# Routing a mixture of experts in two parts: four blocks gathered after 13 of 16 images

## Chip, core and metric

The kernel runs on one core of a Trainium2 chip. The metric is the device time of one execution in microseconds (us). TensorE (PE) has a granted clock of 1.2 or 2.4 GHz; the views give it as a share of full speed (0.50 or 1.00).

## What is computed

A small vision-language layer in float32, cut to what matters (B = 16 images, T = 114 tokens each: one class token, 36 patches, 77 text tokens; width E = 256):

```python
h = concat([cls + patches(x), txt]) + ...          # (16, 114, 256)
h = h + attention(layernorm(h))                    # 16 heads, causal, per image
xf = layernorm(h).reshape(-1, 256)                 # 1824 tokens
probs = softmax(xf @ gate_w); e = argmax(probs)    # 8 experts, top 1
out = h + probs[e] * (gelu(xf @ w1[e] + b1[e]) @ w2[e] + b2[e])
```

Every token goes to exactly one expert, and an expert's hidden width is 1024.

## The kernel before

**Attention.** One image is one tile of 114 rows. A software pipeline of steps `s` runs over the images: in step `s` the scores, softmax and probability transposes of image `s` (`f`), the output projection, residual and second layer norm of image `s-1` (`b`), and the expert logits of image `s-2` (`r`). So two steps, 16 and 17, follow that only finish images 14 and 15. VectorE (DVE) takes the largest score per head, subtracts it and copies a quarter of the transposed probabilities; ScalarE (ACT) exponentiates and copies the rest; GpSimd (POOL) does the two layer-norm roots. SyncE (SP) stores each finished row (norm and residual) to `token_rows` in DRAM (L425).

**Routing.** When the logits are there, DVE chooses the expert of each token (L1176 to L1193), PE counts ranks of tokens within their expert (L858 to L862, and L981, L982 for the last image), and DVE turns counts into blocks of 128 slots: each expert gets ceil(count / 128) blocks, 22 blocks in all at most (`NBLK`). From each token's slot DVE builds one-hot rows `in_slot` (L1322) and `in_blk` (L1316), POOL and DVE tag them (L355), and PE multiplies the two (L989, `tell`) to learn which token sits in which slot, and with which weight. DVE writes `from_row` (L1335), POOL gathers blocks with an indirect DMA (`load_block`, L558).

**Experts.** For each block `k`: PE transposes it (`block_T`, L1007), multiplies by w1 (`hidden`, 16 float32 matmuls of 128x128, L1022), ACT applies gelu (L732), and PE multiplies by w2 (`down`, L1035). `down` uses three fp32r matmuls on upper and lower parts for each chunk; the parts are made by ACT (`upper_w2`, L720) and DVE (`split_act`, L1363 and L1365; `lower_w2`, L1371). The last block alone uses plain float32 matmuls (`down_whole`, 8 of 128x256, L1046) on a copy of its w2. `turn(k)` is `hidden(k+1)`, `block_T(k+2)`, `down(k)`. DVE adds bias, weight and residual (`finish_block`, L1381 and L1384) and POOL scatters the rows (L566). SP loads w1 of each block into a ring of four (L438), from `blk_ex`, the expert of each block; w2 of all experts is loaded during the first attention steps (L419). DVE and ACT read an expert's number from `blk_ex` into a register (`value_load`) and address w2 by it; PE does not.

All order is written out by hand: each engine has one instruction stream, and semaphores are the only ties between them.

## Time and profile before

| | |
|---|---|
| time, three runs | 397.17 us median (396.31 to 399.38) |
| the profiled execution | 395.84 us, its span 393.9 us |
| PE busy | 347.4 us (88%) |
| DVE busy | 296.0 us (75%) |
| ACT busy | 196.5 us (50%) |
| POOL busy | 107.6 us (27%) |
| mean granted PE clock | 0.957 |

The page gives busy time by engine, the span in 40 slices and the chain of work that ended last. Times of other views count from the start of the span; a row of the timeline or the chain begins with start and length in us. The share of busy PE is a mean over stages: the attention runs from about 48 to 205 us, the expert blocks from about 236 to 386 us, and between the two PE is nearly idle.

### The profile page before, as it was taken

Reading aid. Unit: us, or ns where it says so; the run is one execution under the profiler, and the core shown is the slowest. Engines: PE = TensorE matmul, PEld = TensorE weight load, DVE = VectorE, ACT = ScalarE, POOL = GpSimd, SP = SyncE. Lnnn points to the kernel's source line nnn. Section 1 sums busy time; section 2 is a strip of 40 time slices with the busy share of each in tenths; the row PEclk is TensorE's granted clock in tenths of the full one; section 3 lists DMA queues with packets and bytes.
Section 4 is the critical chain, followed back from the end, with each engine's and each line's share of the span. In section 5 each row is a group of like instructions: output and inputs, shape, how many; then the busy total and the mean of one; then the engine's idle time right before and its main releaser. Section 6 shows DMA issues by size and latency. Waiting matters only on the chain.

```text
span 393.9 us, 9614 instructions
## 1 busy us (share of the span) xinstructions
PE 347.4 (88%) x3339; PEld 302.5 (77%) x3339; DVE 296.0 (75%) x552; ACT 196.5 (50%) x474; POOL 107.6 (27%) x176
## 2 busy tenths in 40 slices
PE   4979898889999999999965029999999999999992
PEld 2657666778788877788744019999999999999991
DVE  1964788888888888888885915687878788787880
ACT  1562255555555555555542013565757565665640
POOL 4541523322222222210000240142424243425221
PEclk9999999999999999999996557999999999999998
DMA  6472159910000000000004098566666575754100
GB/s 180 142 250 61 32 182 349 345 50 26 25 24 24 24 24 24 24 24 25 28 25 134 18 315 316 196 216 204 224 198 229 185 260 161 254 166 149 54 0 0
DMA packets 24998, 50.88 MB, mean 129 GB/s; under 512 B 2207, under 2 KB 15240, under 8 KB 24848
## 3 DMA queue, kind: packets, MB, share of 16 engines
q1 hardware_dynamic: 21351, 42.15, 32.6%
q0 software_dynamic: 2816, 7.64, 5.8%
q10 hardware_dynamic: 808, 0.79, 0.6%
q8 instruction: 13, 0.21, 0.2%
q14 instruction: 10, 0.07, 0.1%
HBM read 44.37 MB, written 7.21 MB: 131 GB/s over the span
## 4 chain that ended last, share of the span: by engine, by line
PE 73%; DVE 12%; DMA 4%; ACT 3%; issue 3%; POOL 3%; SPq 1%; DVEq 0%; POOLq 0%; ACTq 0%
PE bank L1022 19%; PE bank L1035 15%; PE bank L881 5%; PE bank L835 5%; PE bank L847 4%; PE bank L960 4%; PE bank L910 4%; DMA work<-token_rows,from_row 3%; PE bank L967 3%; PE bank L922 3%; ACT experts L608 3%; DVE w_ring L1215 2%; PE bank L841 2%; DVE smax L1208 2%; PE bank L755 2%
## 5 line engine op out<-in xcount | busy, mean ns | idle before, releaser
L1022 PE MATMUL bank<-work,w_ring 128*128 128x128 f32 x704 | 84.1, 279 | 0.0
L1022 PEld LDWEIGHTS bank<-work,w_ring 128*128 128x128 f32 x704 | 82.6, 196 | 0.0
L720 ACT ACTIVATE w_up<-experts 128x1024 fp32r x42 | 42.1, 1050 | 49.6 <-PE bank L1035 40.1
L732 ACT ACTIVATE work<-bank,b1T 128x128 f32<-128x128 f32 x176 | 49.8, 365 | 25.3 <-PE bank L1022 25.3
L680 ACT ACTIVATE w_ring<-w_ring 114x456 f32<-114x456 f32 x64 | 36.3, 582 | 33.5 <-DVE w_ring L1215 33.3
L1371 DVE TENSOR_TENSOR w_low<-experts,w_up 128x1024 fp32r<-128x1024 f32 x42 | 49.4, 1218 | 0.7 <-issue 0.6
L1035 PE MATMUL bank<-w_up,act_up 128*128 128x256 f32 x168 | 49.3, 293 | 0.0
L558 POOL DMA_INDIRECT work<-token_rows,from_row x22 | 23.2, 1055 | 95.2 <-DVE work L1384 91.0
L1035 PE MATMUL bank<-w_up,act_low 128*128 128x256 f32 x168 | 47.5, 282 | 0.0
L1035 PE MATMUL bank<-w_low,act_up 128*128 128x256 f32 x168 | 47.4, 282 | 0.0
L1208 DVE TENSOR_REDUCE smax<-bank 114x4 f32<-114x456 f32 x64 | 38.6, 623 | 3.5 <-PE bank L910 3.3
L488 POOL TENSOR_TENSOR rs<-mv,eps 114x1 f32<-114x1 f32 (+2 forms) x23 | 4.4, 191 | 133.8 <-DVE mv L1264 100.8
L1215 DVE TENSOR_TENSOR w_ring<-bank,smax 114x456 f32<-114x456 f32 x64 | 38.4, 620 | 0.0
L1363 DVE CAST act_up<-work 128x1024 fp32r<-128x1024 f32 x21 | 14.6, 696 | 26.7 <-PE bank L1035 23.3
L881 PE MATMUL bank<-ident,w_ring 114*114 114x114 f32 x256 | 32.2, 265 | 2.1 <-ACT w_ring L680 1.9
L566 POOL DMA_INDIRECT out_dram<-work,to_row x22 | 28.4, 1290 | 18.8 <-DVE work L1384 13.3
L1035 PEld LDWEIGHTS bank<-w_low,act_up 128*128 128x128 f32 x168 | 32.1, 191 | 0.0
L1035 PEld LDWEIGHTS bank<-w_up,act_up 128*128 128x128 f32 x168 | 32.0, 191 | 0.0
L1035 PEld LDWEIGHTS bank<-w_up,act_low 128*128 128x128 f32 x168 | 32.1, 191 | 0.0
L835 PE MATMUL bank<-work,attn_w 128*128 128x114 f32 x256 | 31.4, 276 | 0.6 <-ACT work L635 0.6
L835 PEld LDWEIGHTS bank<-work,attn_w 128*128 128x128 f32 x256 | 29.8, 192 | 1.4 <-issue 1.4
L881 PEld LDWEIGHTS bank<-ident,w_ring 114*114 114x114 f32 x256 | 26.4, 138 | 4.5 <-ACT w_ring L680 4.1
(163 smaller groups left out, 595.9 us busy)
## 6 DMA issues: line engine op xcount, KB each, us to landing
w_ring<-in_L_ffn_w_dram SPq DMA_DIRECT2D x22, 1024.0 KB, 5.0
experts<-in_L_ffn_w_dram SPq DMA_DIRECT2D x8, 1024.0 KB, 12.4
token_rows<-work SPq DMA_DIRECT2D x16, 228.0 KB
experts<-in_x_dram SPq DMA_DIRECT2D x3, 576.0 KB, 6.9
rows_room<-in_txt_dram SPq DMA_DIRECT2D x1, 1232.0 KB
attn_w<-in_L_ffn_b_dram SPq DMA_DIRECT2D x1, 1024.0 KB, 6.3
experts<-in_L_tok_W_proj_dram ACTq DMA_DIRECT2D x2, 384.0 KB, 5.7
experts<-in_L_attn_w_attn_dram SPq DMA_DIRECT2D x1, 768.0 KB, 4.5
```

The costliest lines, as they stand in the source:

```text
L558: pool.indirect_dma_start(out=blk_in[:, k % RING, :], out_offset=None, in_=token_rows[:, :], in_offset=bass.IndirectOffsetOnAxis(ap=from_r ...
L566: pool.indirect_dma_start(out=out_rows, out_offset=bass.IndirectOffsetOnAxis(ap=to_row[:, k:k + 1].bitcast(U32), axis=0), in_=blk_out[:, k ...
L680: act.activation(probs[:, g, :, :], probs[:, g, :, :], ACT.Exp, scale=float(DK) ** -0.5)\
L720: act.activation(w2_up[:, part, :], w2_sb[:, bass.ds(e, 1), part, :], ACT.Copy)\
L732: ins = act.activation(actT[:, par, c, :], bank[2 * par + c // 4][:, c % 4 * 128:(c % 4 + 1) * 128], ACT.Gelu, bias=b1T[:, bass.ds(e * FC ...
L835: ins = pe.matmul(A[:, m * T:(m + 1) * T], w_attnT[:, k, m * 128:(m + 1) * 128], xnT[:, par, k, :], start=(k == 0), stop=(k == EC - 1))
L881: ins = pe.transpose(bank[2 + g][0:T, i * T:(i + 1) * T], probs[:, g, i, :], ident[0:T, 0:T])
L1022: ins = pe.matmul(bank[2 * par + n][:, j * 128:(j + 1) * 128], w1_now[:, slot, c, f * 128:(f + 1) * 128], blkT[:, par, c, :], start=(c == ...
L1035: ins = pe.matmul(bank[4 + par][:, 0:E], a[:, c, :], w[:, c, :], start=(c == 0 and n == 0), stop=(c == FC - 1 and n == 2))
L1208: dve.tensor_reduce(smax[:, g, :], bank[2 + g][0:T, 0:HG * T].rearrange("p (h t) -> p h t", h=HG), AX.X, ALU.max).then_inc(max_done, 1)
L1215: dve.tensor_tensor(probs[:, g, :, :], bank[2 + g][0:T, 0:HG * T].rearrange("p (h t) -> p h t", h=HG), smax[:, g, :].unsqueeze(2).to_broad ...
L1371: dve.tensor_tensor(w2_low[:, part, :], w2_sb[:, bass.ds(e, 1), part, :], w2_up[:, part, :].bitcast(F32), ALU.subtract).then_inc(w2_split, 1)
```

## The change

The number of slots is bounded: after 13 images (`FIRST`) 1482 tokens are routed, and 8 experts can leave at most 8 x 127 of them in unfilled blocks, so at least four blocks (`EARLY`) are full whatever the data.

- Logits of images 0 to 12 are chosen from by DVE in step 14; in step 15 PE counts ranks for them, ACT copies the ranks, and DVE finds the four full blocks, between its softmax operations of image 15 and after them. PE's `tell` for the four blocks stands in step 15 ahead of the row sums and the value product of image 15, behind a wait for `tokens_tagged`. ACT takes over one copy of probabilities in that step (`copy_pT(2)`).
- In step 16 DVE reads the tokens of the four blocks, POOL gathers the first two before the layer-norm root of image 15, SP loads two w1 blocks early, and DVE computes the weights. Step 17 is gone: the transposes and logits of image 15 stand between the first expert matmuls.
- Images 13 to 15 and all tokens that did not fit into the four blocks are routed in a second part, whose DVE chain and PE matmuls (`late_ranks`, two `tell`) stand between the pieces of blocks 0 to 3. Those tokens go to 18 blocks (`LATE`); 22 blocks run in all, as before.
- Blocks 0 to 3 use `down_whole` on `w2_sb` itself, addressed by a register of PE; the last block does too, so its copy of w2 by DVE is gone. `down` of blocks 4 to 20 is as before.
- `probs`, `probsT`, `blk_in`, `actT` and the one-hot arrays move to other places in memory, so that early blocks and the last images do not share space.

The diff, cut to its core (the helper functions of the routing are the old statements, one function each, with `link` counting a result and `linked` waiting for all that were counted):

```diff
+    FIRST = 13
+    SECOND = B - FIRST
+    EARLY = -(-(FIRST * T - X * (SLOT - 1)) // SLOT)
+    LATE = NBLK - EARLY
+    FULLS = FIRST * T // SLOT
...
+            def load_w1(k):
...
+            loop_by(2, sp, B - 2, keep)
+            sp.wait_ge(blk_ex_done, 1)
+            load_w1(0)
+            load_w1(1)
+            keep(B - 2, (B - 2) % 2)
+            keep(B - 1, (B - 1) % 2)
+            sp.wait_ge(ld_blk[1], 16)
+            sp.wait_ge(pv_ps, B)
+            load_w1(2)
+            sp.wait_ge(proj_ps, B)
+            sp.dma_start(b2_bc, b2.partition_broadcast(128)).then_inc(ld_b2, 16)
+            load_w1(3)
+            sp.wait_ge(blk_ex_done, 2)
+            for k in range(EARLY, NBLK):
+                load_w1(k)
...
+                if isinstance(s, int) and s == B:
+
+                    for image in range(2):
+                        pool.wait_ge(st_x2[image], 16 * ((FIRST + 1 - image) // 2))
+                    pool.wait_ge(from_row_done, 1)
+                    load_block(0)
+                    load_block(1)
...
+            load_block(2)
+            load_block(3)
+            pool.wait_ge(to_row_done, 1)
+            store_block(0)
...
+            pool.wait_ge(from_row_done, 2)
+            load_block(RING)
...
+            def keep_ranks():
+                act.wait_ge(early_ranks_ps, 1)
+                act.activation(count1[:, :], A[0:T, FIRST * X:(FIRST + 1) * X], ACT.Copy).then_inc(ranks_kept, 1)
+                act.activation(ranks[:, 0:FIRST, :], A[0:T, 0:FIRST * X].rearrange("p (b x) -> p b x", x=X),
+                               ACT.Copy).then_inc(ranks_kept, 1)
...
+                if isinstance(s, int) and s == FIRST + 2:
+                    exp_logits(0, 0, FIRST)
+                    keep_ranks()
...
+            expert(0, 0, split=False)
+            copy_x2T(B - 1)
+            expert(1, 1, split=False)
+            exp_logits(1, FIRST, B)
+            expert(2, 0, split=False)
+            expert(3, 1, split=False)
...
+                pe.matmul(A[0:T, 0:(FIRST + 1) * X], before[:, :], picks[:, 0:(FIRST + 1) * X], start=True, stop=False)
+                for d in range(1, FIRST + 1):
+                    ins = pe.matmul(A[0:T, d * X:(FIRST + 1) * X], ones_bf[:, :], picks[:, 0:(FIRST + 1 - d) * X],
+                                    start=False, stop=(d == FIRST))
+                ins.then_inc(early_ranks_ps, 1)
...
+                    if n is None:
+                        pe.wait_ge(tokens_tagged, 1)
+                        tell(V[:, 0:2 * EARLY], tagged1, FIRST, 0, 2).then_inc(tokens_ps, 1)
...
+            def whole_expert(k):
+                return pe.value_load(blk_ex[0:1, k:k + 1], min_val=0, max_val=X - 1)
+
+            def down_whole(k, par, e, half):
+
+                if half == 0 and not early(k, 2):
+                    pe.wait_ge(y_biased, k - 1)
+                pe.wait_ge(gelu_done, 2 * k + half + 1)
+                for c in range(half * FC // 2, (half + 1) * FC // 2):
+                    ins = pe.matmul(bank[4 + par][:, 0:E], actT[:, par, c, :], w2_sb[:, bass.ds(e, 1), c, :],
                                     start=(c == 0), stop=(c == FC - 1))
-                ins.then_inc(y_ps, 1)
-
...
+            pe.wait_ge(ranks_kept, 2)
             block_T(0, 0)
             block_T(1, 1)
             hidden(0, 0)
-            loop_by(RING, pe, NBLK - 2, turn)
+            normed_T(B - 1, (B - 1) % 2)
+            pe.wait_ge(weights_tagged, 1)
+            tell(bank[5][:, 0:PIECES * EARLY], tagged1, FIRST, 2, 2 + PIECES).then_inc(weights_ps, 1)
+            hidden(1, 1, [0])
+            find_logits(B - 1)
+            hidden(1, 1, [1])
+            block_T(2, 2)
+            pe.wait_ge(blk_ex_done, 1)
+            for e in range(X):
+                pe.wait_ge(ld_w2[e], 16)
+            e = whole_expert(0)
+            down_whole(0, 0, e, 0)
+            late_ranks()
+            down_whole(0, 0, e, 1)
+            hidden(2, 2)
+            block_T(3, 3)
+            e = whole_expert(1)
+            pe.wait_ge(early_weights, 1)
+            down_whole(1, 1, e, 0)
+            pe.wait_ge(tokens_tagged, 2)
+            tell(OX[:, TELLS:TELLS + 2 * LATE], tagged2, B, 0, 2).then_inc(tokens_ps, 1)
+            down_whole(1, 1, e, 1)
+            hidden(3, 3)
+            e = whole_expert(2)
+            down_whole(2, 0, e, 0)
+            block_T(4, 0)
+            down_whole(2, 0, e, 1)
+            hidden(4, 0)
+            pe.wait_ge(weights_tagged, 2)
+            tell(OX[:, TELLS + 2 * LATE:TELLS + (2 + PIECES) * LATE], tagged2, B, 2, 2 + PIECES)\
+                .then_inc(weights_ps, 1)
+            block_T(5, 1)
+            e = whole_expert(3)
+            down_whole(3, 1, e, 0)
+            down_whole(3, 1, e, 1)
+            with pe.Fori(1, (NBLK - 2) // RING) as i:
+                for n in range(RING):
+                    turn(RING * i + n, n)
             turn(NBLK - 2, 0, more=False)
-            down_whole(NBLK - 1, 1)
+            pe.wait_ge(blk_ex_done, 2)
+            e = whole_expert(NBLK - 1)
+            down_whole(NBLK - 1, 1, e, 0)
+            down_whole(NBLK - 1, 1, e, 1)
...
+                if ending:
+                    dve.wait_ge(tokens_ps, 1)
+                    read_tokens(V, 0, EARLY)
...
+                    if routing:
+                        compare_counts()
                     largest(2)
+                    if routing:
+                        sum_full()
                     subtract_largest(1)
+                    if routing:
+                        end_full()
                     largest(3)
+                    if routing:
+                        cap_full()
                     subtract_largest(2)
+                    if routing:
+                        compare_blocks(EARLY, early_end[0:1, 1:])
+                        early_slots()
                     subtract_largest(3)
+                    if routing:
+                        count_ends(EARLY)
+                        find_left_over()
+                        keep_experts(0, EARLY)
...
+                if ending:
+                    dve.wait_ge(l_exp, 1)
+                    sum_exps(first_part)
+                    weight_piece(first_part, 0)
...
+                if routing:
+                    sum_slots(FIRST)
+                    whole_slots(FIRST)
+                    part_slots(FIRST)
+                    cast_slots(FIRST)
+                    find_blocks(in_blk1, FIRST, 0, EARLY)
+                    find_slots(0, FIRST)
+                    tag(tagged1, in_blk1, 0, 2).then_inc(tokens_tagged, 1)
...
+            first = {}
+            copy_block(0, 0)
+            ln2_norm(B - 1, (B - 1) % 2)
+            copy_block(1, 1)
+            dve.tensor_scalar(to_row[:, 0:EARLY], token_of[:, 0:EARLY], float(-T), None, ALU.add)\
+               .then_inc(to_row_done, 1)
+
+            link(dve.tensor_scalar(away[:, :], pos_f[:, 0:FIRST], float(EARLY * SLOT), float(AWAY),
+                                   ALU.is_lt, ALU.mult))
+            dve.wait_ge(weights_ps, 1)
+            read_weights(bank[5][:, 0:PIECES * EARLY], 0, EARLY).then_inc(early_weights, 1)
+
+            keep_logits(B - 1)
...
+            choose(FIRST, B)
+            copy_block(2, 0)
...
+            dve.wait_ge(rank_ps, 1)
+            then(dve.tensor_tensor(count[:, :], count1[:, :], late[:, SECOND, :], ALU.add),
+                 dve.tensor_tensor(ranks[:, FIRST:, :], late[:, 0:SECOND, :],
+                                   count1[:, :].unsqueeze(1).to_broadcast([T, SECOND, X]), ALU.add))
...
+            find_blocks(in_blk2, B, EARLY, LATE)
+            find_slots(FIRST, B)
+            tag(tagged2, in_blk2, 0, 2).then_inc(tokens_tagged, 1)
+
+            dve.wait_ge(blk_ex_done, 2)
+            dve.wait_ge(early_weights, 1)
+            dve.wait_ge(ld_b2, 16)
+            finish_block(0, 0, expert_of((0, 0), first))
+            copy_block(3, 1)
+            dve.wait_ge(tokens_ps, 2)
+            read_tokens(OX[:, TELLS:], EARLY, LATE)
+            finish_block(1, 1, expert_of((0, 1), first))
+            dve.wait_ge(l_exp, 2)
+            sum_exps(second_part)
+            for n in range(PIECES):
+                weight_piece(second_part, n)
+                if n < PIECES - 1:
+                    rest_of_weight(second_part, n)
+            tag(tagged2, in_blk2, 2, 2 + PIECES).then_inc(weights_tagged, 1)
+            copy_block(4, 0)
+            late_blocks = slice(EARLY, NBLK)
+            then(dve.tensor_scalar(vacant[:, late_blocks], token_of[:, late_blocks], float(T), float(NOBODY),
+                                   ALU.is_lt, ALU.mult))
+            then(dve.tensor_tensor(vacant[:, late_blocks], vacant[:, late_blocks], token_of[:, late_blocks], ALU.add))
+            dve.tensor_scalar(to_row[:, late_blocks], vacant[:, late_blocks], float(-T), None, ALU.add)\
+               .then_inc(to_row_done, 1)
+            finish_block(2, 2, expert_of((0, 2), first))
+            dve.wait_ge(weights_ps, 2)
+            then(read_weights(OX[:, TELLS + 2 * LATE:TELLS + (2 + PIECES) * LATE], EARLY, LATE))
+            copy_block(5, 1)
...
```

## Rows read from the trace of the kernel before

**Rows 1.** The page: its first line, the span and the instructions.
```profile
span 393.9 us, 9614 instructions
```

**Rows 2.** Busy time by stretch: length, PE, PEld, DVE, ACT, POOL, PE clock, DMA share, GB/s.
```profile
217.00:226.00 9.00, 0.95 (x16) 0.70 (x16) 8.52 (x26) 0.14 (x1) 2.28 (x1) 0.50 0.03 14
```

**Rows 3.** Chain that ended last, last image to first block: start, length, what.
```profile
204.47 1.02 PE bank L960 x16
...
207.63 1.12 PE bank L922 x4
...
216.49 0.29 DVE count L1294
...
220.68 3.44 DVE work L1322 x2
...
226.42 7.82 DMA work<-token_rows,from_row
...
235.74 0.66 PE bank L1007 x2
236.40 9.14 PE bank L1022 x64
```

**Rows 4.** The same chain in the expert blocks.
```profile
265.81 2.87 PE bank L1035 x24
268.68 3.57 PE bank L1022 x32
...
382.83 3.47 PE bank L1046 x16
```

**Rows 5.** Timeline of DVE in step 15: start, length, line, operation.
```profile
197.80 1.17 DVE L1208 TENSOR_REDUCE smax<-bank 114x4 f32<-114x456 f32 x2 [0.47 <-PE bank L910]
...
202.43 0.41 DVE L1250 TENSOR_TENSOR work<-bank,rows_room 114x256 f32<-114x256 f32 x1
...
205.06 0.41 DVE L1272 TENSOR_SCALAR work<-work,mv,rs 114x256 f32<-114x256 f32 x1 [0.93 <-POOL rs L490]
205.51 1.58 DVE L1222 RECIPROCAL work<-bank 128x228 f32<-128x228 f32 x1
```

**Rows 6.** Groups by line and shape: busy us, mean ns, idle before.
```profile
L1322 DVE TENSOR_TENSOR work<-slot_f,slot_no 114x1024 bf16<-114x1024 bf16 x2 | 3.5, 1804 | 0.0
...
L712 ACT ACT_TABLE_LOAD x1 | 1.3, 1283 | 0.0
L355 DVE TENSOR_TENSOR work<-in_blk,tags 114x1056 bf16<-114x1056 bf16 x1 | 1.3, 1251 | 0.0
...
L1309 DVE TENSOR_TENSOR slot_of<-slot_of,chosen 114x128 f32<-114x128 f32 x1 | 0.3, 291 | 0.0
...
L1303 DVE TENSOR_TENSOR start<-blk_end,nblk 114x8 f32<-114x8 f32 x1 | 0.2, 166 | 0.0
```

**Rows 7.** Busy time by microsecond where the PE clock falls and rises.
```profile
209.00:210.00 1.00, 0.60 (x4) 0.56 (x4) 0.64 (x2) 0.35 (x1) 0.00 (x0) 0.87 0.00 0
...
240.00:241.00 1.00, 1.00 (x9) 1.00 (x8) 0.00 (x0) 1.00 (x4) 0.00 (x0) 0.77 1.02 418
```

**Rows 8.** DMA issues of gathers, at 226 to 236 and 240 to 340: median landing.
```profile
work<-token_rows,from_row POOLq DMA_INDIRECT x4, 8.1
...
work<-token_rows,from_row POOLq DMA_INDIRECT x13, 3.7
```

**Rows 9.** Timeline of PE's small matmuls, the first at full clock.
```profile
200.28 0.47 PE L930 MATMUL bank<-gate_sb,work 128*114 128x8 f32 x4
...
213.93 1.57 PE L860 MATMUL bank<-chosen_bf,ones_bf 114*114 114x120 bf16 x15
...
226.66 1.06 PE L989 MATMUL bank<-work 114*128 114x66 bf16 x16 [2.00 <-DVE work L355]
```

**Rows 10.** Register work of DVE's and ACT's queues: ns min/median/max, first and last start.
```profile
L1356 DVEq TENSOR_LOAD <-blk_ex x27: 299/306/558, 236.5 to 379.4; - x27
...
L732 ACTq FUSED_REGOPS  x176: 46/46/46, 239.8 to 380.3; - x176
```

More of the change, by code:

```diff
@@ L348, in attention_steps @@
                 step(2 * i + 1, 1)
-            for s in range(B - 2, B + 2):
+            for s in range(B - 2, B + 1):
                 step(s, s % 2)
-        def tag(eng, first, last):
-            shape = [T, B, last - first, NBLK]
-            return eng.tensor_tensor(tagged[:, :, first:last, :], in_blk[:, :, :].unsqueeze(2).to_broadcast(shape),
-                                     tags[:, :, first:last].unsqueeze(3).to_broadcast(shape), ALU.mult)
         def entry(n):
@@ L736, in expert @@
                         ins.then_inc(gelu_done, 1)
-                if not early(k, 1) and not last:
+                if split:
                     act.wait_ge(y_ps, k)
                     upper_w2(k, e)
+            expert(0, 0, split=False)
[4 more added lines that the diff above has]
+            expert(3, 1, split=False)
+            act.wait_ge(blk_ex_done, 2)
             for e in range(X):
                 act.wait_ge(ld_w2[e], 16)
-            loop_by(2, act, NBLK - 1, expert)
-            expert(NBLK - 1, 1, last=True)
+            with act.Fori(EARLY // 2, NBLK // 2 - 1) as i:
+                expert(2 * i, 0)
+                expert(2 * i + 1, 1)
+            expert(NBLK - 2, 0)
+            expert(NBLK - 1, 1, split=False)
         @block.tensor
@@ new lines, in tell, with normed_T @@
+            def tell(out, tagged, images, first, last):
+                for b in range(images):
+                    ins = pe.matmul(out, in_slot[:, b, :], tagged[:, b, first:last, :].rearrange("p f k -> p (f k)"),
+                                    start=(b == 0), stop=(b == images - 1))
+                return ins
+            def normed_T(r, par):
+                pe.wait_ge(x2n_ready, r + 1)
+                for k in range(EC):
+                    ins = pe.transpose(OX[:, k * T:(k + 1) * T], x2[:, par, k * 128:(k + 1) * 128],
+                                       ident[0:T, 0:T])
+                ins.then_inc(x2T_ps, 1)
@@ L865, in _, with find_logits @@
+            def find_logits(r):
+                pe.wait_ge(x2T_copied, r + 1)
+                for k in range(EC):
+                    ins = pe.matmul(OX[0:T, LOGITS:LOGITS + X], x2T[:, k, :], gate_sb[:, k, :],
+                                    start=(k == 0), stop=(k == EC - 1))
+                ins.then_inc(logit_ps, 1)
             norm_T(0, 0)
@@ L925, in attention @@
                 if r is not None:
[L926 to L932 removed]
+                    find_logits(r)
                 if f is not None:
@@ new lines, in _ @@
+            compare_blocks(LATE, late_end[0:1, :])
+            link(dve.scalar_tensor_tensor(out=slot_of[:, :, :], in0=start[:, :].unsqueeze(1).to_broadcast([T, B, X]),
+                                          scalar=float(SLOT), in1=ranks[:, :, :], op0=ALU.mult, op1=ALU.add))
+            count_ends(LATE)
+            own_slots(B)
+            keep_experts(EARLY, LATE)
+            sum_slots(B)
+            linked()
+            link(dve.tensor_tensor(pos_f[:, 0:FIRST], pos_f[:, 0:FIRST], away[:, :], ALU.add))
@@ L1408, in _ @@
-            split_act(0, 0)
-            copy_block(2, 0)
-            for k in range(1, RING):
-                turn(0, k, k, first)
             with dve.Fori(1, (NBLK - 2) // RING) as i:
```

485 lines of the change are left out of this document (268 added, 217 removed).

## Prediction

> **What bounds the kernel.** I read the page first: the span is 393.9 us [rows 1] in an execution of 395.84 us, so 1.9 us lie around the span. This execution is 0.3% below the median of 397.17; I sum against it and shift the result by that ratio. Then I read the busy time by stretch. From 217 to 226 us PE is busy 0.95 of 9 us while DVE is busy 8.52 [rows 2]: DVE's routing chain alone sets the time there. Then the chain that ended last: the row sums of image 15 start at 204.47, the matmuls of blocks 0 and 1 at 236.40 [rows 3]. So 31.9 us pass between the last full attention work and the first expert work. In them stand the tail of image 15, the count at 216.49, the building of `in_slot` (3.44 us) and a gather of 7.82 us [rows 3]. After that PE sets the pace: one turn is 2.87 (`down`) + 3.57 (`hidden`) plus a block's transposes [rows 4]. Work taken out of the 31.9 us is worth its full length; work added to PE behind it costs its full length.
>
> **Part one, steps 14 and 15.** DVE gets the choosing of 13 images in step 14. An operation of 114x128 takes 0.29, one of 114x8 takes 0.17 [rows 6]; three of some 0.28 stand ahead of the copy that PE waits for, and the other four fit into DVE's wait for POOL's root (0.93 in the pattern of [rows 5]). I take +0.9 us for step 14. In step 15 the first maximum starts at 197.80 and the residual at 202.43, 4.63 later [rows 5]; with the delay they are at 198.7 and 203.3. Nine inserted operations (0.17 to 0.28 each, some overlapping) add 1.5: residual at 204.8. The ranks that they need are 14 small matmuls on PE, at most 14/15 of 1.57 us [rows 9], in a step in which PE no longer projects a next image; ACT's two copies of them end before DVE asks. Behind the residual come 0.41 + 0.28 + 0.43 + 0.28 + 0.33 (residual, left-over slots, statistics, own slots, logits and moments), then six small operations (some 1.2), the block match (0.2), 1664 columns of `in_slot` at 1.72 us per 1024 (half of 3.44, [rows 3]) = 2.8, and the tag of 104 columns (0.25 by 1251 ns for 1056 and a floor of 0.17, [rows 6]). That is 6.2, so `tokens_tagged` comes at 211.0. The 13 matmuls of `tell` cost 13/16 of 1.06 [rows 9] = 0.9: 211.9. From here two chains run side by side. The gather: three DVE operations (0.6), POOL's issue at 212.8, landing 3.7 later at 216.5 when no w1 loads are ahead of it, 8.1 when four are [rows 8]. Only two w1 loads are ahead, issued at about 205.5, so I take 3.7. Image 15: sums 1.0 to 1.6, reciprocal 1.58 [rows 5], product 0.4, projection 1.12 [rows 3], residual, block 0's transpose, DVE's statistics and weights (some 1.9), a copy (0.43), block 1's transpose 0.66 [rows 3]. That adds up to 219.8 to 220.9; the image, not the gather, ends last. **`hidden(0)` starts at 220.5 instead of 236.4, 15.9 us earlier.** The price is that image 15's sums, at 204.47 before, wait until 212 for the routing; PE stands from about 207 to 211.
>
> **Blocks 0 to 3 with part two between them.** Before, block 3's `down` ends at 268.68, where the next `hidden` starts [rows 4]. After, PE does until the same point:
> - five `hidden`: 5 x 3.57 = 17.9 [rows 4];
> - four whole products: 4 x 3.47 = 13.9, where four split ones took 4 x 2.87 = 11.5 [rows 4]; PE pays 2.4 us more so that ACT and DVE need not split;
> - four `block_T` and `normed_T` at half of 0.66 [rows 3]: 1.7; logits 0.5; `late_ranks` 4/15 of 1.57 = 0.3 to 0.4 [rows 9];
> - 45 matmuls of three `tell`: 3.0 by the row at half clock, 1.5 if they scale with the clock [rows 9]; I take 2.2;
> - the clock: the first two `hidden` took 9.14 where 2 x 3.57 = 7.14 are due [rows 3, 4], 2.0 lost, and the clock returned near 240.5, while they ran [rows 7]. PE stands in step 15 too, so I take the same 2.0;
> - four register loads on PE. The trace has none on PE; DVE's take 0.31 and some register work [rows 10], about 0.6 in all. Below, 0 (hidden behind queued matmuls); above, 4 x 0.6 = 2.4. Each stands behind a product or `hidden`, so I take half, 1.2;
> - short waits: 1.0.
>
> The sum is 40.8, rounded to 40.5 for what overlaps: 220.5 + 40.5 = 261.0, **7.7 us ahead of 268.68**. So of 15.9 gained, about half goes back into PE work that part two and the unsplit products bring.
>
> The Trainium skill (Perfetto Trace Analysis, Sequencer Loop) says that a sequencer pushes engine instructions into a queue and goes on; no run here shows it for a load on PE. By it the four loads would be free and the sum 1.2 us lower.
>
> What must hide: DVE's second chain, from the ranks to the tagged rows. Before, the count starts at 216.49 and `in_slot` at 220.68 [rows 3]: 4.2 us. To this I add `late_end` and the pushed slots (0.17 each), three operations for the experts of blocks (0.7), `in_slot` for 3 images (0.65) and a tag of 576 columns (0.7), together 6.6. PE has meanwhile half a product, `hidden(2)`, a transpose and half a product: 1.74 + 3.57 + 0.33 + 1.74 = 7.4. It fits with 0.8 to spare. The gather of block 4 is next: DVE needs about 1.9 behind the tag for `finish_block(0)` and a copy and 0.6 to read the tokens, POOL first stores block 0, and landing takes 3.7: some 6.5 us behind the tag, when PE has 0.9 + 1.74 + 3.57 + 1.74 = 7.95 to do. It fits with about 1.4 to spare. ACT's switch of its table to the exponential and back (1.28 each, [rows 6]) falls between the gelus of blocks 1 and 2, where ACT has a whole `hidden` of time; without that cover it would cost 2.6.
>
> **The rest.** From 268.68 to 393.9 nothing changes: 125.2 us. At the end one more register load on PE (0 to 0.6, I take 0.3); the copy of the last w2 was not on the chain. Span after: 261.0 + 125.2 + 0.3 = 386.5; execution 388.4, which is 7.4 us less; against the median, 397.17 - 7.4, about **390 us**. Bounds of the small terms (loads 0 to 3, `tell` 1.5 to 3, waits 0 to 2, step 15 a microsecond either way) give 387 to 393 for this case.
>
> **Rivals.**
> 1. *A second hole at the hand-over.* Block 4's gather lands as the first four did, 8.1 instead of 3.7 [rows 8], because w1 loads of blocks 4 to 6 were issued some microseconds before it. Less the 1.4 to spare, PE stands 3.0 us; if the clock falls again, 2.0 more [rows 3, 4]: 393 to 395. For it: the margin is small, and the clock did fall (0.87 in the microsecond from 209) after PE's work had thinned out [rows 7]. The Trainium skill (TensorE: Matmul & The Clock Gate, HAM oscillation) warns that batches of matmuls separated by waits each begin at the slow clock; by that rule the trace agrees. Against the rival: gathers among loads landed in 3.7 in the steady state [rows 8].
> 2. *Step 15 is slower than its sum.* Every inserted DVE operation waits for the one before, and PE, ACT and DVE hand results to each other in it. If these hand-offs cost 4 us, or the first gather lands late (8.1, at 220.9), the early blocks start at 224.5: 394.
> 3. *Register addresses on PE (the other side).* All 8 matmuls of a whole product take w2 at a register's address; PE had none before. An ACT instruction so addressed costs its queue 46 ns [rows 10], and at two passes per matmul 16 x 46 = 0.7 us per block hides under 3.47. If each pass instead drained PE and cost 0.3 us, five blocks would lose 5 x 16 x 0.3 = 24 us: 414. It decides at 7.4 / 80 = 0.09 us a pass, and it is slower by over 1% from 0.14. Against it: ACT's and DVE's addressed operations stand back to back.
> 4. *The hole is only moved:* none of part two is hidden. Then its chain of 6.6 and the way to block 4 of 6.5, less the product and a half between them, stand open: some 8 us back, 398, no change.
>
> **How the numbers follow.** Forecast 0.62, rival 1 0.14, rival 2 0.11, rival 4 0.06, rival 3 0.07. A measurement of this kernel tells about 1% (4 us) from no change: faster is below 393.2, slower above 401.1. Faster: the forecast and a third of rivals 1 and 2, less its own upper tail, 0.68. Same: the rest of rivals 1, 2 and 4, 0.25. Slower: rival 3, 0.07. The range that leaves out rival 3, the upper half of rival 4 and the lowest tail is 386 to 397.
>
> **What would show it.** Right: the first w1 matmul near 220, row sums of image 15 near 212, block 3's product done near 261, no PE gap above 1.5 us between them, turns of some 6.7 us behind (2.87 + 3.57 and a transpose), and the mean of the whole product's matmuls as before. Wrong: a PE gap that ends with the gather of block 4 (rival 1) or with DVE's tag (rival 4), a step 15 above 15 us (rival 2), whole products above 4 us at full clock (rival 3).

## The result, and the profile after

The changed kernel took 382.54 us in the median (380.7 to 383.42, four runs) where the kernel before took 397.1 beside it: a ratio of 0.963, with a 95% interval of 0.958 to 0.968. It is faster, as forecast, but by 14.6 us and not by 7; the forecast of 390 and its range, from 386, lie above it. The profiled execution took 382.35 us against 395.84 before, so the terms below are compared within these two. The page of after, its span, two engines and the clock in 40 slices, which answer to [rows 1]:

```profile
span 380.5 us, 9673 instructions
...
PE 350.0 (92%) x3332; PEld 302.6 (80%) x3332; DVE 282.3 (74%) x570; ACT 192.0 (50%) x471; POOL 104.4 (27%) x176
...
PEclk9999999999999999999998599999999999999998
```

PE has 2.6 us more to do than before and the span is 13.4 us shorter: what went is standing time. The one slice with a low clock, the 23rd (209.3 to 218.8), is step 15 and the hand-over. The chain that ended last, from the residual of step 15 to the first expert matmuls (start, length, work), answers to [rows 3]:

```profile
204.16 0.43 DVE work L1509
...
206.54 0.07 DVE in_slot L1380
206.61 1.65 issue
208.25 0.27 DVE tag_room L1388
...
208.66 0.50 PE bank L926 x13
...
209.58 0.18 DVE from_row L1399
...
210.73 1.24 POOL rows_room L571
211.97 0.30 issue
212.28 5.17 DMA rows_room<-token_rows,from_row
217.44 0.04 issue
217.49 0.69 PE bank L1054 x2
218.18 4.65 PE bank L1069 x32
```

The 1.65 us of "issue" are `in_slot` still at work: the timeline has it from 206.45 for 1.88 us. `hidden(0)` starts at 218.18 where it started at 236.40, 18.2 us earlier. Its length of 4.65 instead of 3.57 shows the clock; the granted clock (the column behind POOL) in four stretches of 4 us tells where it fell:

```profile
202.00:206.00 4.00, 1.81 (x12) 1.15 (x12) 3.86 (x19) 3.17 (x7) 0.41 (x2) 1.00 0.00 0
206.00:210.00 4.00, 1.34 (x25) 0.99 (x29) 3.27 (x9) 0.00 (x0) 0.32 (x1) 0.58 0.90 300
210.00:214.00 4.00, 3.81 (x48) 2.64 (x41) 2.57 (x5) 0.77 (x2) 2.18 (x2) 0.50 0.90 307
214.00:218.00 4.00, 2.83 (x12) 2.12 (x11) 2.59 (x11) 1.08 (x2) 1.36 (x3) 0.50 0.35 113
```

It fell to its lower level (0.50, 1.2 GHz) while PE waited for the tag, and stayed there for all of image 15's tail. The last two columns show the two early w1 loads (DMA share 0.90). They were issued at 205.27 and 206.49 and landed 4.9 and 8.5 us later, so the second, until about 215.0, runs beside the first gathers.

Behind `hidden(0)` the chain of after goes on like this, to the end of block 3's product at 255.13 (the point that was at 268.68, [rows 4]):

```profile
236.88 0.41 PE bank L926 x16
...
238.91 6.01 DMA rows_room<-token_rows,from_row
244.92 0.04 issue
244.96 0.44 PE bank L1054 x2
245.40 1.73 PE bank L1094 x8
247.13 3.57 PE bank L1069 x32
...
251.41 3.72 PE bank L1094 x16
255.13 3.57 PE bank L1069 x32
```

The row to look at is the gather of block 4: issued at 238.91, landed 6.01 us later. PE waits 0.57 us for it. From there on the two kernels are alike: 125.4 us from 255.13 to the end of the span, 125.2 before from 268.68.

So the gain of 13.4 us is 18.2 at the start of the expert blocks, less 4.7 in the stretch of blocks 0 to 3 (36.95 us instead of 32.28), less 0.2 behind it. The forecast had 15.9 less 8.2, less 0.3. The early start and the order came in kind as forecast; what the sum got wrong is sizes on both sides, and the experiments ask where they come from.

### The profile page after: what moved, and what is told of

Read it like the earlier page. It is cut to its first block, busy times and chain, and to the rows that moved or that the text cites. A ratio compares the mean times of both kernels' runs of the same rounds, so it can differ in the third digit from the quotient of the medians.

```text
span 380.5 us, 9673 instructions
## 1 busy us (share of the span) xinstructions
PE 350.0 (92%) x3332; PEld 302.6 (80%) x3332; DVE 282.3 (74%) x570; ACT 192.0 (50%) x471; POOL 104.4 (27%) x176
## 4 chain that ended last, share of the span: by engine, by line
PE 71%; DVE 13%; DMA 5%; issue 3%; POOL 3%; ACT 3%; SPq 1%; DVEq 0%; POOLq 0%; ACTq 0%
PE bank L1069 18%; PE bank L1081 12%; PE bank L888 5%; PE bank L960 5%; DMA rows_room<-token_rows,from_row 4%; PE bank L980 4%; PE bank L900 4%; PE bank L1094 4%; PE bank L1031 4%; DVE w_ring L1450 3%; PE bank L1038 3%; DVE smax L1443 3%; ACT experts L641 3%; PE bank L894 2%; PE bank L996 2%
## 5 line engine op out<-in xcount | busy, mean ns | idle before, releaser
L1069 PE MATMUL bank<-blkT,w_ring 128*128 128x128 f32 x704 | 83.6, 278 | 0.0
L1069 PEld LDWEIGHTS bank<-blkT,w_ring 128*128 128x128 f32 x704 | 82.1, 194 | 0.2
L775 ACT ACTIVATE rows_room<-bank,b1T 128x128 f32<-128x128 f32 x176 | 49.8, 366 | 28.8 <-PE bank L1069 28.7
L571 POOL DMA_INDIRECT rows_room<-token_rows,from_row x22 | 22.9, 1043 | 78.6 <-DVE blk_out L1595 72.5
L1582 DVE TENSOR_TENSOR w_low<-experts,w_up 128x1024 fp32r<-128x1024 f32 x34 | 40.0, 1219 | 0.1
L1081 PE MATMUL bank<-w_up,act_up 128*128 128x256 f32 x136 | 39.9, 293 | 0.0
L579 POOL DMA_INDIRECT out_dram<-blk_out,to_row x22 | 27.5, 1252 | 35.6 <-DVE blk_out L1595 30.4
L724 ACT ACTIVATE w_ring<-bank 114x456 f32<-114x456 f32 x49 | 26.5, 545 | 4.7 <-PE bank L960 3.7
L1574 DVE CAST act_up<-rows_room 128x1024 fp32r<-128x1024 f32 x17 | 11.9, 699 | 20.6 <-PE bank L1081 17.2
L1460 DVE RECIPROCAL work<-bank 128x228 f32<-128x228 f32 x16 | 25.2, 1573 | 2.6 <-PE bank L1031 2.6
```

The costliest lines, as they stand in the source:

```text
L579: pool.indirect_dma_start(out=out_rows, out_offset=bass.IndirectOffsetOnAxis(ap=to_row[:, k:k + 1].bitcast(U32), axis=0), in_=blk_out[:, k ...
L724: act.activation(probsT[:, g, :, :, :], bank[2 + g][0:T, 0:HG * T].rearrange("p (c v t) -> p c v t", c=EC, v=2), ACT.Copy).then_inc(copied, 1)
L775: ins = act.activation(actT[:, par, c, :], bank[2 * par + c // 4][:, c % 4 * 128:(c % 4 + 1) * 128], ACT.Gelu, bias=b1T[:, bass.ds(e * FC ...
L1069: ins = pe.matmul(bank[2 * par + n][:, j * 128:(j + 1) * 128], w1_now[:, slot, c, f * 128:(f + 1) * 128], blkT[:, par, c, :], start=(c == ...
L1081: ins = pe.matmul(bank[4 + par][:, 0:E], a[:, c, :], w[:, c, :], start=(c == 0 and n == 0), stop=(c == FC - 1 and n == 2))
L1582: dve.tensor_tensor(w2_low[:, part, :], w2_sb[:, bass.ds(e, 1), part, :], w2_up[:, part, :].bitcast(F32), ALU.subtract).then_inc(w2_split, 1)
```

## The experiments

Each kernel is the changed one with one more edit, where nothing else is said. Ratios are against the kernel before, run on the same chip. As spread between executions of one kernel matters here, the changed kernel itself was run once more.

> The changed kernel once more, beside the next three: 380.7 to 383.5 us as in its first runs, the same stages within 0.5 us except where the PE clock rises at another moment (block 0's hidden took 4.65 us at a clock that rose inside it).

It took 381.73 us (381.21 to 383.51), ratio 0.964 (0.962 to 0.966). In this profile `hidden(0)` began at 217.33, PE did not wait for block 4's gather, and block 3's product ended at 254.07, 1.1 us ahead of the first profile. (The timeline puts the same start of the first profile at 217.97, the chain at 218.18; from here on starts are those of the timeline.) So a difference of a microsecond between single profiles tells nothing, and the expected 0.5 us for each stage was too narrow.

**Does a register load on PE cost time?** Each load of a whole product's expert number is made four times, 15 loads more.

```diff
             def whole_expert(k):
+                for _ in range(3):
+                    pe.value_load(blk_ex[0:1, k:k + 1], min_val=0, max_val=X - 1)
                 return pe.value_load(blk_ex[0:1, k:k + 1], min_val=0, max_val=X - 1)
```

> Each of the five register loads on PE is made four times (15 loads more). Theory A (a load runs in PE's queue ahead of the array and costs nothing while matmuls are queued, so the 1.2 us of my sum were not there): the span from the first w1 matmul to the end of block 3's product stays at 36.9 us, within 0.7, and the end moves by less than 1 us. Theory B (a load stops PE for some 0.6 us, half or all of it seen, and the time was saved elsewhere): 12 loads more in that stretch cost 3.6 to 7.2 us there, and the kernel is 4 to 9 us slower than the changed one.

389.3 us, 6.8 more (ratio 0.980, 0.974 to 0.986). First the rows of the load in the changed kernel, on PE's sequencer (min/median/max ns, first and last start):

```profile
L1086 PEldq TENSOR_LOAD <-blk_ex x5: 297/306/508, 225.8 to 367.4; - x5
L1086 PEldq FUSED_REGOPS  x5: 151/151/165, 226.4 to 367.8; - x5
L1086 PEldq SEQ_ASSERT  x5: 18/18/28, 226.6 to 368.0; - x5
```

Then the PE timeline, the first product of the changed kernel, and three products of the one with four loads (in brackets PE's idle time ahead):

```profile
227.47 1.89 PE L1094 MATMUL bank<-experts,rows_room 128*128 x8
```
```profile
230.08 1.99 PE L1096 MATMUL bank<-experts,rows_room 128*128 x8 [1.16 <-ACT rows_room L775]
...
246.92 1.99 PE L1096 MATMUL bank<-experts,rows_room 128*128 x8 [0.61 <-issue]
...
257.09 3.72 PE L1096 MATMUL bank<-experts,rows_room 128*128 x16 [2.00 <-issue]
```

One load costs 0.31 + 0.15 + 0.02 = 0.48 us of the sequencer. The first is done by 226.6, while the matmuls ahead of the product run until 227.47: the sequencer was 0.9 us ahead of the array, and the load fell into that lead, without a gap. Four loads, 1.9 us, use the lead up, and five gaps of 0.6 to 2.0 us open (the two not shown are 0.68 and 0.81). Together they are 5.3 of the 7.0 us by which this profile's span is longer; another 0.9 is block 0, which ran longer at the low clock (5.71 us for 4.85). (ACT's operation in the first bracket is a gelu that the product does not need: in the changed kernel it ends at 228.7, with the product long under way.) The lead was the cover; one load needs half of it. The Trainium skill (Perfetto Trace Analysis, Sequencer Loop) has the sequencer push engine instructions into a queue and go on; the trace agrees, and shows how far ahead it was.

**Does the place of `tell` in step 15, or the two early w1 loads, set the start?** The first edit lets image 15's sums and product go ahead of `tell`, the second moves block 1's w1 load behind the gather, the third does both.

```diff
                     pe.wait_ge(v_copied, f + 1)
-                    if n is None:
-                        pe.wait_ge(tokens_tagged, 1)
-                        tell(V[:, 0:2 * EARLY], tagged1, FIRST, 0, 2).then_inc(tokens_ps, 1)
...
                         next_mask(NG - 1)
+                    if n is None:
+                        pe.wait_ge(tokens_tagged, 1)
+                        tell(V[:, 0:2 * EARLY], tagged1, FIRST, 0, 2).then_inc(tokens_ps, 1)
```
```diff
             load_w1(0)
-            load_w1(1)
...
             sp.wait_ge(ld_blk[1], 16)
+            load_w1(1)
```

> In step 15 PE does image 15's sums and value product before the tell of the four blocks instead of behind its wait. Theory A (the gather of blocks 0 and 1, which landed 5 us after its issue, ends last before the first w1 matmul): image 15's residual comes at about 214 instead of 215.1, the first w1 matmul stays at 218.2 within 0.3, and the time is that of the changed kernel within 0.5 us. Theory B (image 15, held by the wait, ends last, as my prediction had it): the first w1 matmul comes at 217.0 and the time falls by 1.1 us.

> SP loads only block 0's w1 ahead of the first gathers; block 1's goes behind them. Theory A (w1 loads in flight make the gathers slow, and image 15's chain is only some 0.1 us ahead of them): the first two gathers land 3.7 to 4 us after their issue instead of 5, block 1's transpose moves from 217.5 to 217.3 or so, limited now by DVE's copy of block 0, and the time stays within 0.5 us. Theory B (the gather alone ends last and image 15 has slack): the first w1 matmul comes at 216.9 and the time falls by 1.2 us. Theory C (the loads do not slow the gathers): landing stays at 5 us.

> Both: tell behind image 15's products, and one w1 load ahead of the gathers. Theory A (two chains end together before the first w1 matmul, so only both edits move it): the first w1 matmul comes at about 217.0, 1.1 us earlier than in the changed kernel, and the time falls by about 1 us. Theory B (a third wait, such as w1 itself or the weights, holds it): it stays at 218.2.

The first: 382.41 us, ratio 0.964 (0.958 to 0.969), no change. The sums started earlier, at 206.92 instead of 209.08, but ran at half clock all the same, and they held `tell` until 210.12: from `in_slot` to `hidden(0)` passed 11.3 us instead of 11.5. The second: 387.68, 5.1 more (ratio 0.978, 0.972 to 0.984), and with both edits 386.31 (0.974, 0.969 to 0.979). PE timeline of the second:

```profile
216.99 5.15 PE L1069 MATMUL bank<-blkT,w_ring 128*128 128x128 f32 x32
...
225.80 2.87 PE L1069 MATMUL bank<-blkT,w_ring 128*128 128x128 f32 x16 [3.15 <-DMA w_ring<-in_L_ffn_w_dram]
```

Without the second load ahead of them the first two gathers landed 3.6 and 3.7 us after their issue, instead of 4.9 and 5.17 (5.1 and 4.2 in the second execution of the changed kernel), and block 0 began at 216.99, a microsecond before 217.97 (and 0.3 before the 217.33 of the second execution). But block 1's w1, issued at 218.70, landed 6.96 us later, and PE stood 3.15 us for it and ran the next half at a low clock. None of the three theories had this wait. So the place where that load slows the gathers, by 0.5 to 1.5 us, is the cheaper one.

**What would a TensorE that never slows be worth?** Useless matmuls (114 rows by 456 columns, bf16, into a bank that nothing reads any more) fill PE's waits; their results are thrown away. First only in step 15's wait, then also ahead of the two transposes, then with block 1's w1 load moved behind the residual of image 15; last that move alone.

```diff
+            def rest_awake(times):
+                for n in range(times):
+                    pe.matmul(bank[0][0:T, 0:HG * T], ident_bf[:, :], mask_bf[:, :, :].rearrange("p h t -> p (h t)"),
+                              start=True, stop=True)
...
                     if n is None:
+                        pe.wait_ge(ranks_kept, 2)
+                        rest_awake(14)
                         pe.wait_ge(tokens_tagged, 1)
```
```diff
+            rest_awake(10)
             block_T(0, 0)
+            rest_awake(3)
             block_T(1, 1)
```
```diff
             load_w1(0)
-            load_w1(1)
             keep(B - 2, (B - 2) % 2)
+            sp.wait_ge(resid_done, B)
+            load_w1(1)
```

(The kernel with the moved load has 3 and 4 in place of 10 and 3.)

> PE makes 14 idle bf16 matmuls of 114x456 while it waits in step 15 for the tags. They are extra work and change no result. Theory A (image 15's tail and block 0 pay for the clock that falls in that wait): the granted clock stays at 1.00 until at least 212, the sums take 1.0 instead of 1.75 us and the projection 1.1 instead of 2.05, and block 0's hidden takes 3.6 to 4.7 us; the first w1 matmul stays near 217.5 to 218.2 because of the gather. The time is 0 to 1.5 us lower. Theory B (the clock falls whatever PE does in the wait): sums at 1.75, no change.

> The changed kernel with idle matmuls on PE in three holes: 14 in step 15 behind the copies of the probabilities, 10 ahead of block 0's transpose, 3 ahead of block 1's. Theory A (the slow clock costs only what block 0's hidden and block 1's transpose lose, since the gather sets the start): clock 1.00 from 200 to 225, the first w1 matmul still at 217.3 to 217.8, block 0's hidden 3.6 instead of 4.65, so 1.0 to 1.5 us less in all. Theory B (what is gained at the start is given back at the gather of block 4, which then stands out by as much): block 3's product ends where it did, 255.1, and the time is the same within 0.5 us.

> Idle matmuls as there (14, 3 and 4) and block 1's w1 load issued behind image 15's residual, so that only one load is ahead of the first gathers, but 5 us earlier than in the kernel where it waited for the gather to land. Theory A (gather and image tail both end the wait; with both shortened the start moves): the gathers land 3.7 to 4 us after issue, the first w1 matmul comes at 216.0 to 216.6, block 0's hidden takes 3.6, no wait for block 1's w1, 2 to 3 us less in all. Theory B (w1 of block 1 lands late again): a wait ahead of its hidden as before, time same or longer than the changed kernel.

> Only block 1's w1 load moved behind image 15's residual, no idle matmuls. Theory A (the image's tail at the slow clock ends 0.1 us ahead of the gather): the gathers land in 3.7 to 4, the first w1 matmul comes 0.1 to 0.3 us earlier, or 1.0 where the clock rises early as in the run with one load; the time stays within 1 us of the changed kernel. Theory B (gather alone): 1.2 us less in every run.

Measured: 384.69 (0.969, 0.965 to 0.973), 384.56 (0.968, 0.966 to 0.970), 383.05 (0.966, 0.964 to 0.969), and 382.89 (0.964, 0.962 to 0.966) for the move alone. None is better than the changed kernel, and the first two are some 2 us slower, which no theory had; in their profiles PE waits 1.54 and 1.36 us for block 4's gather. The first kept the clock through step 15 (sums 0.98 instead of 1.75 us, projection 1.12 instead of 2.05), yet the gather landed no sooner; PE stood for it, and the clock fell there instead. In the second's profile the clock had fallen before the matmuls began, so that 14 of them, which took 2.87 us in the first, took 5.54 us and held `tell` until 211.78:

```profile
206.44 5.54 PE L946 MATMUL bank<-mask_bf,ident_bf 114*114 114x456 bf16 x14 [0.77 <-ACT w_ring L724]
211.78 0.53 PE L926 MATMUL bank<-tag_room,in_slot 114*128 114x8 bf16 x13
```

The third had both chains shortened. Its clock was full all through (mean 0.997), block 0 took 3.74 us and was done at 220.4 instead of 222.7. PE timeline, block 0, and the transpose of block 4:

```profile
216.85 3.74 PE L1077 MATMUL bank<-blkT,w_ring 128*128 128x128 f32 x32
...
243.89 0.44 PE L1062 MATMUL bank<-ident,rows_room 128*128 128x128 f32 x2 [1.29 <-DMA rows_room<-token_rows,from_row]
```

The 2.2 us won at the start shrank to 1.1 at the end of block 3's product (254.05 instead of 255.13): 0.3 went into waiting for w1, 0.7 more into waiting for block 4's gather (1.29 instead of 0.57). So half of what was won ahead is given back at the hand-over in this execution, and the 1.1 that is left is the spread of the changed kernel itself. It is not always given back: in the execution with a useless product on POOL (below) the clock was full in block 0 without any useless matmul, block 4's gather landed in 5.4 us (6.7 here, 6.01 in the changed kernel), PE did not wait for it, and block 3's product ended at 253.33, 1.8 us ahead of the changed kernel's first profile. That execution took 380.18 us. What a full clock brings to the end thus hangs on how long that gather takes.

**Where did 1 us of `in_slot` go?** I had priced 1664 columns by half of a row pair of 3.44 us; they took 1.88. In the kernel before, POOL multiplied the tags beside that pair. The kernel before with that one operation on DVE, and the changed kernel with a useless product on POOL (114x704, bf16) beside `in_slot`:

```diff
-            pool.wait_ge(in_blk_done, 1)
-            tag(pool, 0, 2).then_inc(tokens_tagged, 1)
...
+            dve.wait_ge(in_blk_done, 1)
+            tag(dve, 0, 2).then_inc(tokens_tagged, 1)
             for half in range(2):
```
```diff
...
                 if isinstance(s, int) and s == B:
+                    pool.tensor_tensor(scrap[:, :], scrap[:, :], scrap[:, :], ALU.mult)
```

> The kernel before, with the first tag made by DVE ahead of in_slot instead of by POOL beside it. Theory A (DVE's one-hot operation runs at half speed while POOL runs a tensor operation; the row of 1804 ns that I took was the mean of 2390 beside POOL and 1218 alone): both halves of in_slot take 1.22 us, the tag on DVE about 0.85, and the stretch from in_blk to the end of in_slot is 3.2 to 3.3 us instead of 3.44; time unchanged within 1%. Theory B (the first half is slow for another reason, such as its place in memory): 2.39 and 1.22 again, and the kernel is 0.8 us slower.

> The changed kernel with one useless bf16 product of 114x704 on POOL beside the first in_slot of DVE (POOL takes 2.28 us for that shape). Theory A (DVE halves its speed beside POOL): in_slot of 1664 columns takes 2.9 to 3.1 us instead of 1.88, the tags and the first w1 matmul come 1.0 to 1.2 us later, and the end 1.0 to 1.2 us later, since PE never catches up. Theory B (no tie): 1.88 us and no change. Theory C (tie, but slack ahead of the first w1 matmul): in_slot 3 us, end unchanged.

The line of `in_slot` in the kernel before (min/median/max ns) and POOL's tag beside it (timeline), then the line of `in_slot` in the kernel before with the tag on DVE:

```profile
L1322 DVE TENSOR_TENSOR work<-slot_f,slot_no x2: 1218/1804/2390, 220.6 to 221.7; 114x1024 bf16<-114x1024 bf16 x2
...
220.76 2.28 POOL L355 TENSOR_TENSOR work<-in_blk,tags 114x704 bf16<-114x704 bf16 x1 [9.40 <-DVE in_blk L1316]
```
```profile
L1322 DVE TENSOR_TENSOR work<-slot_f,slot_no x2: 1217/1217/1217, 223.3 to 224.4; 114x1024 bf16<-114x1024 bf16 x2
```

This kernel was run once and took 398.57 us (the kernel before beside it 395.7 to 398.9), which says nothing of the time. The timeline of the changed kernel, DVE, and of the one with the useless product, DVE and POOL:

```profile
206.32 0.21 DVE L1374 TENSOR_TENSOR in_blk<-slot_f,blk_no 114x52 bf16<-114x52 bf16 x1
206.45 1.88 DVE L1380 TENSOR_TENSOR in_slot<-slot_f,slot_no 114x1664 bf16<-114x1664 bf16 x1
```
```profile
206.31 1.40 DVE L1377 TENSOR_TENSOR in_blk<-slot_f,blk_no 114x52 bf16<-114x52 bf16 x1
207.63 1.88 DVE L1383 TENSOR_TENSOR in_slot<-slot_f,slot_no 114x1664 bf16<-114x1664 bf16 x1
...
206.28 1.36 POOL L594 TENSOR_TENSOR scrap<-scrap 114x704 bf16<-114x704 bf16 x1
```

An operation of 52 columns took 1.40 us instead of 0.21 because POOL's began 0.03 us ahead of it, at 206.28, and it ended 0.07 us behind POOL's end at 207.64. DVE was not slowed, it was shut out; both theories of a tie had half speed in `in_slot` itself, which kept its 1.88. In the kernel before it is the same: the first half, which ran first, has 1218 ns, the second 2390, and POOL's operation ended at 223.04, 1.3 us into it. POOL's own 2.28 us fit the same reading: it began 0.16 us behind DVE's first half, and from 221.7, where DVE's second half begins, to 223.04 is just the 1.36 us that a product of this size takes when it runs first. So it seems to have been shut out in its turn. The mean of 1804 in [rows 6] and the 3.44 in [rows 3] are full speed plus one such lock-out of 1.17. The Trainium skill (SBUF — State Buffer, SBUF: two separate sides) says that a DVE operation with two SBUF inputs and a GpSimd operation that reads SBUF take a shared pair of ports by an exclusive lock for the whole instruction; the trace agrees, to 0.1 us.

The time of the changed kernel with the useless product did not move: 382.6 us, ratio 0.965 (0.961 to 0.969). Its tag came 1.18 us later, and `hidden(0)` started at 217.92 all the same: in that execution the clock came back (0.92 in 213 to 215, where the changed kernel's stood at 0.50) and block 0 ran at full clock (3.74). In the second execution of the changed kernel the clock also came back at 213, and there `hidden(0)` began 0.6 us earlier, at 217.33. So the runs show the cost on DVE, and not that it reaches the end.

**Has part two time to spare?** Three useless one-hot operations of 114x1664 (some 1.9 us each) stand in DVE's second chain, ahead of its tag.

```diff
             find_slots(FIRST, B)
+            for _ in range(3):
+                linked()
+                link(dve.tensor_tensor(in_slot[:, 0:FIRST, :],
+                                       slot_f[:, 0, 0:FIRST].unsqueeze(2).to_broadcast([T, FIRST, SLOT]),
+                                       slot_no[:, :].unsqueeze(1).to_broadcast([T, FIRST, SLOT]), ALU.is_equal))
             tag(tagged2, in_blk2, 0, 2).then_inc(tokens_tagged, 1)
```

> The changed kernel with three useless operations of 114x1664 (1.9 us each, 5.7 in all) in DVE's second chain, ahead of the tags of part two. Theory A (part two is hidden with a margin of 1.5 us at its tell and none at the gather of block 4, which PE already awaits for 0.6 us): PE stands 5 to 6 us more before block 3's product, in two places, the clock may fall for a short time, and the kernel is 5 to 7 us slower than the changed one. Theory B (part two has much slack, which is why the change brought more than I forecast): less than 2 us slower.

389.18 us, 6.6 more than the changed kernel's 382.54 (ratio 0.980, 0.976 to 0.984). PE timeline:

```profile
242.43 0.66 PE L926 MATMUL bank<-tag_room,in_slot 114*128 114x36 bf16 x16 [4.14 <-DVE tag_room L1388]
242.93 3.76 PE L1094 MATMUL bank<-experts,rows_room 128*128 x8
```

Of some 5.7 us put in, 1.5 were spare and 4.14 are PE's wait; behind it the granted clock was 0.50 (242 to 246) and half a product took 3.76 us instead of 1.9. So holding up part two costs its length, less the 1.5, plus a slow start. (Not all of the 6.6 lies there: in this profile block 0, ahead of the held place, took 6.34 us for 4.85, since the clock rose only at 223.) One thing more stands in this profile: block 4's gather, issued at 245.87 with the w1 loads over (DMA share 0.02 and less from 244 to 246), landed in 3.4 us, where the changed kernel's took 6.01 (DMA share near 1.0).

## Why the prediction was wrong, step by step

**Right: the mechanism.** The chain ahead of the experts was the price, blocks 0 to 3 cover part two, and what follows is unchanged (125.4 us for 125.2). The rows of before that carried this [rows 2 to 4] were read rightly, but for the row pair of `in_slot`.

**Wrong in size: the way to `tokens_tagged`**, 208.5 instead of 211.0. The residual of step 15 came at 204.16 (forecast 204.8). `in_slot` took 1.88 (forecast 2.8): the row pair of 3.44 held one lock-out by POOL, which the changed kernel has no reason to meet, since the tag is DVE's there. The small operations between took 2.3 (forecast some 3.1, as each was priced alone; in the timeline of after they overlap by about 0.1 at several places: the logits' copy runs from 205.18 to 205.34, the next operation begins at 205.26). Together 2.4 of the 6.0 us by which the span was missed, where the forecast allowed step 15 a microsecond either way.

**Right in sum, by luck in its parts: from the tag to `hidden(0)`**, 9.7 us (forecast 9.5). Not the image alone ended last: the gather landed at 217.44, and image 15's copy of block 0 was done at 217.29. The gather took 5.17 instead of 3.7, since the second early w1 load was still on the queues, as the runs that moved it show (3.6 to 4.2), and the clock, at 0.50, made the sums and the projection slow (2.05 us for the 1.12 of [rows 3]). The experiments agree with two chains that end together. Counted from the start of the four blocks' `tell`, `hidden(0)` came after 9.3 and 8.7 us in the two executions of the changed kernel, after 9.05 with the image alone made faster, after 8.3 and 8.4 with the gathers alone, and after 8.1 with both: little more than the executions differ without an edit.

**Wrong in size: blocks 0 to 3**, 36.95 instead of 40.5 us. By term:

| term | forecast | measured |
|---|---|---|
| five `hidden`, the clock in them | 17.9 + 2.0 | 19.1 |
| four whole products | 13.9 | 14.3 |
| transposes | 1.7 | 1.3 |
| logits, `late_ranks` | 0.85 | 0.5 |
| 45 `tell` matmuls | 2.2 | 1.1 |
| four register loads | 1.2 | 0 |
| waits | 1.0 | 0.7 |

The two that were taken at half of their bounds both came out at the lower end or below it. The `tell` matmuls cost 25 ns each in the chain. The row of before [rows 9] is one of the timeline, recorded at half clock. The same kind of row of after, at full clock, is half as long:

```profile
236.71 0.56 PE L926 MATMUL bank<-tag_room,in_slot 114*128 114x36 bf16 x16
```

So scaling by the clock was right (1.6 us in the timeline for the three, 1.5 forecast as the lower bound). But a length of the timeline counts what overlaps the next operation, and in the chain this `tell` has 0.41. The loads cost nothing, as their rows and the experiment with four of each show. The clock cost 1.1 here, since it came back within `hidden(0)`; in other executions of the changed kernel and its variants `hidden(0)` took 3.74 to 6.34 us, so the clock cost 0 to 2.6, and the 2.0 of the forecast lies within that.

**Rivals.** 1, the hole at the hand-over, happened in its first step only: block 4's gather took 6.01 instead of 3.7, behind three w1 loads issued from 233.2 (in the run with part two held, the gather came when such loads were over, and landed in 3.4), the margin (forecast 1.4, measured 1.7) was used up, and 0.57 us stayed open; 0 to 1.54 in the executions of the variants that change only the start. The clock did not fall in it. 2 fell: step 15 was faster than its sum. 3 fell: the whole products took 3.5 to 3.7 us, near the last block's 3.47 before [rows 4]. 4 fell: part two was done 1.5 us before PE asked.

**The step that failed.** The mechanism held, and the sizes of four terms did not. For `in_slot` the sum of two unlike operations stood where the shorter was right, and with the small operations the way to the tag was 2.4 us too long. `tell` was priced at 2.2, by a row that counts overlap, and cost 1.1. The register loads were taken at the middle of their bounds, 1.2, and cost nothing. The clock, with `hidden`, was 0.8 too high in this execution, and it differs from one execution to the next. These make up 5.5 of the 6.0 us. In the median the forecast missed by 7.5: it also carried over the 1.3 us by which the profiled execution of before lies below its median, while that of after, 382.35, lies 0.2 below its own.

**What stays open.** Why the clock returned at about 213 in some executions and only near 220 in others, with nearly the same work ahead of it, no run here settles. Nor is an early return enough: where it came back at 213, it stayed through block 0 in one execution (`hidden(0)` 3.74 us) and fell again at 216 in three, while PE waited (5.0, 5.15 and 6.34 us). No variant beat the changed kernel by more than its own spread.

## What to carry to other kernels

Ahead of taking a duration from a group of two, look at both: a mean of 1804 was one operation at 1218 and one that had been shut out. Price control instructions by what is queued ahead of them on their engine, not by their own length: one load at each place was free, and fifteen more cost 0.45 us each. A duration for a sum is best taken from the chain, as a timeline length counts the overlap with what follows (0.56 for 0.41 us). And where two chains end within a fraction of a microsecond, expect nothing from shortening one of them: of seven such edits three moved nothing, two cost 2 us, and two opened a new wait of 2.5 to 3 us.

## What the hardware showed that was not expected

DVE's operation of 0.21 us took 1.40 us beside POOL's product, some 1.2 us of it waiting. A register load on PE takes 0.48 us of its sequencer, and the sequencer ran 0.9 us ahead of the array at that place. A gather of 128 rows took 3.7 us in the steady state of the kernel before, among w1 loads [rows 8], and 3.6 to 3.7 where the one early w1 load of 1 MB had landed before it. It took 3.8 to 5.2 with a second such load still running for a part of its time, and block 4's took 5.4 to 7.0 behind three (DMA share near 1.0), but 3.4 when it was held until those were over. POOL issued a gather 0.9 us after `from_row` was written, so that in the changed kernel 5.9 to 7.7 us lie between a written index and a landed block.
